# A mixture-of-experts decoder layer: reading second weights in place, two gate quotients moved, pads spread between reads

## The edit

Four edits. (1) `w2_now` and VectorE's copy into it are gone; TensorE loads the expert's column from `block_tab` into a register of its own (once a step, between up and down) and the second product reads `w2` in place at that register's address. The wait on the copy goes with it. (2) TensorE waits for the expert weights and the early table ahead of block 0, and for the late table (s_tab at 2) right behind `table_pe`. (3) On GpSimd the quotient for B is made before step B's two sends, and that for B+2 between the first and the second tile of step B+1; for this a step with `LAST_SENDS` yields ahead of each tile. (4) SyncE sends one pad behind each of the reads of blocks 18 to 25, where all 8 stood ahead of block 18.

```diff
-        w2_now = sb("w2_now", [P, 2, F])
...
-            send_pads(sp, range(E))
             for c in range(PADS_AT, EARLY):
                 read_rows(sp, 0, c)
+                if c - PADS_AT < E:
+                    send_pads(sp, (c - PADS_AT,))
...
                 if not own and isinstance(h, int) and c in LAST_SENDS:
-                    route_pool(h, c, LAST_SENDS[c])
+                    for tile in LAST_SENDS[c]:
+                        yield
+                        route_pool(h, c, [tile])
...
-        def expert_pe(h, c, _):
+        def expert_pe(h, c, cols):
             n = U * h + c
+
+            def col(lead):
+                if c + lead not in cols:
+                    cols[c + lead] = nc.tensor.value_load(table_at(0, n + lead), min_val=0, max_val=(E - 1) * F)
+                return cols[c + lead]
...
                 half = (c - 1) % 2
+                at = col(-1)
                 nc.tensor.wait_ge(s_gelu, n)
-                nc.tensor.wait_ge(s_w2_now, n)
                 wait(nc.tensor, s_y, n - 2)
                 for f in range(FC):
-                    mm = nc.tensor.matmul(p_y[half], hidden[:, half, f * P:(f + 1) * P], w2_now[:, half, f * P:(f + 1) * P],
+                    mm = nc.tensor.matmul(p_y[half], hidden[:, half, f * P:(f + 1) * P], w2[:, bass.ds(at + f * P, P)],
                                           start=(f == 0), stop=(f == FC - 1))
...
-            if block_there(h, c, 1):
-                at = col(1)
-                wait(nc.vector, s_down, n)
-                nc.vector.tensor_copy(w2_now[:, (c + 1) % 2, :], w2[:, bass.ds(at, F)]).then_inc(s_w2_now, 1)
...
             pe.wait_ge(s_probs, 4 * B)
+            pe.wait_ge(s_moe_w, 16 * B)
+            pe.wait_ge(s_tab, 1)
+            cols = {}
...
             table_pe()
+            pe.wait_ge(s_tab, 2)
             expert_steps(pe, expert_pe, 20)
...
             expert_pool(0, 2, None)
+            go(steps[B], 3)
+            ratio_pool(B)
             go(steps[B], ALL)
-            ratio_pool(B)
             expert_pool(0, 3, None)
             expert_pool(0, 4, None)
+            go(steps[B + 1], 4)
+            ratio_pool(B + 2)
             go(steps[B + 1], ALL)
             expert_pool(0, 5, None)
-            ratio_pool(B + 2)
```

More of the change, by code:

```diff
@@ L278, in build @@
         s_gTraw, s_gT, s_up, s_gelu = sem("gotT_in_psum"), sem("gotT_made"), sem("hidden_in_psum"), sem("hidden_made")
-        s_w1_now, s_w2_now, s_down, s_y = sem("w1_copied"), sem("w2_copied"), sem("y_in_psum"), sem("y_weighted")
+        s_w1_now, s_down, s_y = sem("w1_copied"), sem("y_in_psum"), sem("y_weighted")
         s_read = [sem(f"results_read{i}") for i in range(len(PARTS))]
@@ L1315, in _ @@
             pe.wait_ge(s_probs, 4 * B)
+            pe.wait_ge(s_moe_w, 16 * B)
+            pe.wait_ge(s_tab, 1)
+            cols = {}
             for c in (-2, -1, 0):
-                expert_pe(0, c, None)
+                expert_pe(0, c, cols)
             go(steps[B - 1], ALL)
-            expert_pe(0, 1, None)
+            expert_pe(0, 1, cols)
             go(steps[B], 3)
-            expert_pe(0, 2, None)
+            expert_pe(0, 2, cols)
             go(steps[B], ALL)
-            expert_pe(0, 3, None)
-            expert_pe(0, 4, None)
+            expert_pe(0, 3, cols)
+            expert_pe(0, 4, cols)
             go(steps[B + 1], ALL)
-            expert_pe(0, 5, None)
-            expert_pe(0, 6, None)
+            expert_pe(0, 5, cols)
+            expert_pe(0, 6, cols)
             go(steps[B + 2], ALL)
-            expert_pe(0, 7, None)
-            expert_pe(0, 8, None)
+            expert_pe(0, 7, cols)
+            expert_pe(0, 8, cols)
             go(steps[B + 3], ALL)
             for c in range(9, 20):
-                expert_pe(0, c, None)
+                expert_pe(0, c, cols)
             table_pe()
+            pe.wait_ge(s_tab, 2)
             expert_steps(pe, expert_pe, 20)
```

## The program it belongs to

```python
x = x + self_attention(layernorm(x))          # 16 heads of 8, window 32
x = x + cross_attention(layernorm(x), ctx)    # window 16
h = layernorm(x)
topw, topi = top_k(softmax(h @ gate_w), 2)    # 8 experts
topw = topw / topw.sum(-1)
x = x + sum over the two experts e of a token: topw * (gelu(h @ w1[e]) @ w2[e])   # 128 -> 512 -> 128
```

## The kernel as it stood

| | |
|---|---|
| median of 3 runs | 527.29 us (526.48 to 527.38) |
| profiled execution | 529.45 us, of which the span is 527.3 us |
| TensorE busy | 473.5 us, 90% of the span |
| VectorE, ScalarE, GpSimd busy | 363.3, 358.0, 307.5 us |
| mean granted clock of TensorE | 0.989 |

### One profiled run, no edit

The page is one execution under the profiler, slowest core; times in us unless marked ns, Lnnn a source line. Parts: engine busy times, 40 slices in busy tenths (PEclk is TensorE's granted clock), DMA queues, the critical chain, the costliest instruction groups (busy, mean ns, idle before and its releaser), DMA issues.

```text
span 527.3 us, 29060 instructions
## 1 busy us (share of the span) xinstructions
PE 473.5 (90%) x11117; PEld 381.6 (72%) x11117; DVE 363.3 (69%) x1271; ACT 358.0 (68%) x1051; POOL 307.5 (58%) x415
## 2 busy tenths in 40 slices
PE   2599999999998989998999999898978999999991
PEld 1276767767776667776777776666977899999991
DVE  5377888888886745777877878987656444444863
ACT  3376777778776768787888888777544466665651
POOL 2444445454453535387787787676777455555662
PEclk9999999999999999999999999999999899999996
DMA  8311111111111100011101111121223222227273
GB/s 233 98 57 51 51 49 60 50 50 60 46 53 44 29 14 18 14 35 44 38 30 41 36 33 47 34 60 45 54 67 104 77 73 72 71 71 270 59 208 112
DMA packets 40966, 35.03 MB, mean 66 GB/s; under 512 B 6445, under 2 KB 37295, under 8 KB 40896
## 3 DMA queue, kind: packets, MB, share of 16 engines
q1 hardware_dynamic: 35712, 24.69, 16.4%
q0 software_dynamic: 4320, 8.53, 4.9%
q10 hardware_dynamic: 864, 0.86, 0.6%
HBM read 18.63 MB, written 11.68 MB: 58 GB/s over the span
## 4 chain that ended last, share of the span: by engine, by line
PE 74%; DVE 6%; issue 6%; DMA 5%; POOL 3%; SPq 2%; ACT 2%; DVEq 1%; POOLq 0%; ACTq 0%
PE p_probsT L634 10%; PE p_scores L1230 8%; PE p_att_bank L624 8%; PE p_scores L517 8%; PE p_scores L562 5%; PE p_qk L1239 4%; PE p_v_bank L587 4%; PE p_probsT L1239 4%; PE p_scores L511 4%; PE p_att_bank L572 3%; PE p_qk L529 3%; PE p_qk L538 2%; PE p_v_bank L603 2%; PE p_att_bank L941 2%; DMA got<-sent_rows 2%
## 5 line engine op out<-in xcount | busy, mean ns | idle before, releaser
L763 POOL TENSOR_TENSOR k_heads<-qk,consts 128x512 f32<-128x512 f32 x64 | 67.0, 1047 | 86.8 <-DVE qk L825 56.1
L1298 POOL DMA_INDIRECT expert_results<-weighted,result_at x71 | 74.1, 1044 | 52.0 <-ACT weighted L1264 39.1
L864 DVE TENSOR_REDUCE shift<-p_scores 128x8 bf16<-128x512 f32 (+1 forms) x128 | 74.0, 618 | 24.9 <-PE p_scores L517 24.7
L661 ACT COPY probsT<-p_probsT 128x512 f32<-128x512 f32 x128 | 75.6, 591 | 21.1 <-PE p_probsT L634 20.9
L1230 PE MATMUL p_scores<-gotT,w_now 128*128 128x128 f32 x568 | 76.8, 279 | 4.9 <-issue 2.8
L634 PE MATMUL p_probsT<-consts,probs 128*128 128x128 f32 x512 | 78.7, 276 | 0.0
L667 ACT ACTIVATE probs<-p_scores 128x512 f32<-128x512 f32 x128 | 77.9, 609 | 0.1
L1009 POOL DMA_INDIRECT sent_rows<-row,slot_u x64 | 65.6, 1025 | 16.6 <-issue 14.6
L1230 PEld LDWEIGHTS p_scores<-gotT,w_now 128*128 128x128 f32 x568 | 69.7, 193 | 6.6 <-ACT gotT L1256 3.4
L720 ACT COPY values<-p_v_bank 32x128 f32<-32x128 f32 x256 | 68.4, 267 | 2.3
L1253 ACT ACTIVATE hidden<-p_scores 128x512 f32<-128x512 f32 x71 | 42.4, 597 | 32.7 <-PE p_scores L1230 32.7
(11 more groups left out here) (160 smaller groups left out, 924.3 us busy)
## 6 DMA issues: line engine op xcount, KB each, us to landing
got<-sent_rows SPq DMA_DIRECT2D x71, 66.0 KB, 1.9
swapped<-raw SPq DMA_DIRECT2D x64, 64.0 KB, 1.9
w<-w_in SPq DMA_DIRECT2D x32, 128.0 KB, 2.3
back<-expert_results SPq DMA_DIRECT2D x7, 512.0 KB, 6.1
ctxT<-ctxT_in SPq DMA_DIRECT2D x32, 64.0 KB, 2.0
x<-x_in SPq DMA_DIRECT2D x4, 448.0 KB, 9.5
out<-x SPq DMA_DIRECT2D x7, 256.0 KB
expert_results<-weighted,result_at POOLq DMA_INDIRECT x71, 2.3
```

What stands on the lines that cost most here:

```text
L661: nc.scalar.copy(probsT[:, 4 * half:4 * half + 4, :], p_probsT[:, :].rearrange("p (m q) -> p m q", q=P)).then_inc(s_pT, 1)
L763: nc.gpsimd.tensor_tensor(k_heads[:, :, BLK:], qk[:, 1:2, :].to_broadcast([P, G, P]), cv(C_HEAD, G).unsqueeze(2).to_broadcast([P, G, P]), ...
L864: nc.vector.tensor_reduce(shift[:, half * 8:half * 8 + 8], p_scores[:, half * 8:half * 8 + 8, low:WIN], AX.X, ALU.max).then_inc(s_max, 1)
L1298: nc.gpsimd.indirect_dma_start(out=results, out_offset=bass.IndirectOffsetOnAxis(ap=result_at[:, slot:slot + 1], axis=0), in_=weighted[:, ...
```

## On the chip

The kernel now needs 1.4% less time.

The changed kernel takes 520.28 us, median of 4 runs (518.34 to 521.63), beside 527.34 of the kernel before: ratio 0.9855, 95% interval 0.9815 to 0.9895. In a second set of runs it took 518.61 (6 runs) beside 528.24 (20 runs): 0.9833 [0.9797, 0.9869]. The forecast was 518.6.

A forecast was written before the change was run, and what follows sets the result against it. TensorE bounds the kernel, with 9.7 us of holes, restarts and half clock between up(5) and up(20). Less 0.75 for the table wait and 0.2 for loads, 8.7 us off 527.3 gives 518.6; range 517.3 to 526.5.

The forecast's parts named there:

- the holes: TensorE idle before up(7), up(11) and block 18's transpose, 1.17, 2.12 and 2.79 us; all were to close.
- the half clock: TensorE at 1.2 instead of 2.4 GHz after block 18's hole; to go with that hole, 1.8 us.
- the new wait: TensorE stands behind the table's matmuls until VectorE has written the late table: 0.75 us lost, once.
- quotients, up 5 to 11: GpSimd's quotients come 2.6 and 3.9 us earlier, so TensorE's waits before up(7) and up(11) go: 3.4 us.
- hole ahead of block 18: TensorE's wait for SyncE's read, issued behind eight pads; spreading the pads removes 2.79 us.
- VectorE's copy: Dropping the second-weights copies closes smaller holes in steps 9 to 17, about 1 us with restarts; 0 in the steady stage.
- value loads not hidden: TensorE's value load between up and down shows where its sequencer is not ahead: 0.2 us allowed in all.
- no wait: Sign in the profile after: VectorE no longer waits at L1063 for GpSimd's quotient.
- the 9.7: Holes, restarts and half clock between up(5) and up(20): 9.7 us of 38.99, beside 29.3 of TensorE's work.
- TensorE's sequencer: A step needs 1.4 to 1.75 us of sequencer beside 1.90 of array, so no steady-stage cost.
- the rival of the other side: TensorE's sequencer bounds every step, deciding from 2.05 us a step; at 2.2, 537 us; chance 0.11.
- a next wait: Rival: results, reads, VectorE's table steps or value loads take part of the gain, 520 to 525.5 us; chance 0.2.

The follow-up runs named there:

- quotients alone: Only the two GpSimd quotients moved earlier, on the kernel before; second-weights copies and pads as before: 524.79 us, ratio 0.9950.
- quotients with pads: Moved quotients and spread pads on the kernel before, VectorE's second-weights copies left in, no new table wait: 522.49 us, ratio 0.9901.
- late wait: All four edits, with TensorE's wait for the late table moved from ahead of step 25 instead of step 20: 517.75 us, ratio 0.9808 to before.
- whole: All four edits on the kernel before: 520.28 us, ratio 0.9855; run again without edit, 518.61 us, ratio 0.9833.
- pads alone: Only the spread pads, one behind each read of blocks 18 to 25, on the kernel before: 524.58 us, ratio 0.9933.
- two loads: All four edits plus a second value load of the same entry ahead of every down on TensorE: 552.45 us, one run.
- in place alone: Second weights read in place and the new table waits, on the kernel before; quotients and pads as before: 527.85 us, ratio 1.0000.

## Afterwards

### Why the prediction was right, and where a size was off

It was right in size and in mechanism: the holes were named with their causes, and each closed. That the sum comes within 0.3 us is in part luck, for its errors cancel: the half clock was put 0.4 too high, the new wait and the loads together 0.6 too dear. By its own steps, on the profiles (the sum in the last row is what up 5 to 20 gained):

| term | forecast us | measured us | from |
|---|---|---|---|
| quotients, up 5 to 11 | 3.4 | 3.5 | before, less quotients alone |
| hole ahead of block 18 | 2.79 | 2.65 | up 11 to 17: before, less quotients with pads |
| half clock | 1.8 | 1.4 | up 17 to 20: the same two |
| VectorE's copy, steps 5 to 20 | about 1, up to 1.7 | 1.9 | quotients with pads, less late wait |
| new wait for the table | -0.75 | -0.39 | late wait, less whole |
| value loads not hidden | -0.2 | not seen | |
| up 5 to 20 | 8.7 | 9.03 | 38.99 less 29.96 |

**Quotients.** Taken to the clock of before, up(11) is at 390.11 us (forecast 390.7), the quotients are ready at 378.2 and 387.0 (378.6 and 387.7), and VectorE is there at 379.2 and 386.8 (379.9 and 387.6). Only the word "no wait" was too strong, by 0.25 us, which TensorE doesn't feel.

**VectorE's copy** is the term that was mis-sized. I had looked at one pair of steps in which the pace was 1.89 us, found 1.56 without the copy, and taken the holes to be what TensorE's timeline of before showed. The copies' ends in the trace of before show that pace already: up(12) to up(16) each start 0.1 to 0.2 us behind theirs. What it costs from there on, in and behind the steps with the long table operations, lay under SyncE's hole, in which VectorE could recover. With that hole and GpSimd's out of the way the copies alone hold TensorE by 1.9 us in steps 5 to 20, and 0.4 more ahead of that: up(4) to up(5) takes 2.91 us with them and 2.49 without. In my sum it was the remainder of the 9.7, which was nearly right at 1.7 (9.7 less 3.4, 2.79 and 1.8); "about 1" in the text was not.

**Pads.** The transpose of block 18 is at 401.38 on the clock of before (forecast 402), with no hole. A read and a pad take 2.28 to 2.65 us, 2.4 on average over six (396.92 to 411.38), where I had 2.3, and the reads stay ahead.

**Half clock.** It went with the hole, as I said, but the tie is looser than I had it. With the quotients alone the hole was there and, in the profiled execution, the full clock too. The traces have it both ways: the clock fell around idle times of 2.31, 2.33, 2.73, 2.79 and 2.94 us, in attention around one of 1.08, and did not behind 2.10, 2.12 and 2.90. Over the runs it does hang on the hole: the mean clock is that of before where the hole ahead of block 18 stays (0.9897 with the quotients alone), and 0.003 higher where it is gone (0.9924 with the pads alone, 0.9922 with both). So the term was a fair average price, and no certain one. What decides it in a single execution stays open.

**TensorE's sequencer.** The forecast of 1.4 to 1.75 us a step holds, but for one step in eight: 1.54 outside the loop, 1.72 in it and 2.3 at the loop's end, and steps of 1.90 us in the steady stage, 66.46 for 35 of them with and without the change. What I had not seen is how near it is, 0.1 us a step; the rival of the other side, decided from 2.05, is what two loads show. The load's median of 303 ns is that of VectorE, so the 600 ns rule of the Trainium skill (DMA: Bandwidth & Descriptors, Latency and other measured facts) isn't borne out on this engine either, if it means the instruction; the whole load, with its register operations and gaps, is 0.65 and near it.

**The rivals.** No part of the gain was taken by results, reads or loads; that a next wait takes it is true of each edit by itself. The parts of the experts' gain on the profiles are: in place alone -0.3, quotients alone 5.3, pads alone 3.9, which is 8.9, and together 9.6. That they nearly add is chance of the clock. Quotients alone and pads alone each count the half clock's 1.6, so together they are 7.5 and not 9.2. The copies' gain is nothing alone, where SyncE's pads set the end of the hole. On the quotients it is 0.1 and on the pads 0.6, but in these two profiles a stretch at half clock stands against it that the other of the pair doesn't have; with 1.6 us for that stretch it is 1.7 and 2.2 (estimates from one profile each). On both it is 2.1, with no such stretch on either side.

### What to carry to other kernels

Where three engines are late by turns at the same array, the one that looks harmless may show its price only when another is out of the way: cost an edit on the kernel with its neighbours' edits in, and don't drop it because it is worth nothing alone. Before you credit an edit with a gain in one profile, look whether that profile's clock is that of the kernel's other runs: here it made 1.6 us. Work moved from a busy engine to the bounding engine's sequencer is free only up to that sequencer's own pace; a doubled load and a few met waits measure how much is left, and here it was 5% of a step. Put a wait nearer to its first use, not right behind the work that leads to it: 0.39 us here.

### What the runs showed of the hardware

- A product whose operand stands at a register's address keeps the array as long as one at a fixed address, 275 ns. It costs a register operation of 46 ns on TensorE's sequencer, four a step here.
- A value load on TensorE takes 303 ns by its record and 0.65 us of the sequencer's pace with what comes with it. The same step is 0.2 us dearer for the sequencer inside the loop (1.72 against 1.54), and another 0.5 to 0.6 at the loop's end.
- Behind an idle time of 2.90 us TensorE's granted clock stayed at its upper level, and behind 2.31 us it fell to the lower one, each in one profile. The same kernel's clock fell in one profile at a place where it stayed up in another. A stretch at the lower level in steps 17 to 20 cost 1.63 us.
